# Two spaces of 128 bytes in SBUF that move the weights and all that lies behind them

**Profiler page.** One profiled execution on the slowest core, in us unless ns is written; L12 is line 12 of the kernel. 1 busy time (PEld: TensorE's weight loads), 2 busy tenths in 40 slices (PEclk: granted clock), 3 DMA queues, 4 the chain that ended last, 5 costly groups with the idle time before them and its releaser, 6 DMA issues.

```text
span 897.1 us, 14951 instructions
## 1 busy us (share of the span) xinstructions
PE 889.7 (99%) x4726; PEld 792.0 (88%) x4726; DVE 573.3 (64%) x1575; ACT 348.3 (39%) x800; POOL 253.6 (28%) x379
## 2 busy tenths in 40 slices
PE   8999999999999999999999999999999999999997
PEld 7888888888888888998998998999999999999997
DVE  6555444444357535677777777777677677786786
ACT  5444343333234323434434424434334334334333
POOL 1010010010110004524515515425425335245240
PEclk9999999999999999999999999999999999999999
DMA  6978676999662564656756756757657667667664
GB/s 238 308 265 287 212 252 198 305 337 281 200 192 102 173 211 145 184 180 191 232 159 194 243 159 202 214 163 229 200 168 228 181 178 222 191 182 220 188 202 152
DMA packets 105604, 187.71 MB, mean 209 GB/s; under 512 B 15926, under 2 KB 66870, under 8 KB 105526
## 3 DMA queue, kind: packets, MB, share of 16 engines
q1 hardware_dynamic: 105526, 186.76, 67.6%
HBM read 143.20 MB, written 49.81 MB: 215 GB/s over the span
## 4 chain that ended last, share of the span: by engine, by line
PE 96%; DMA 1%; POOL 1%; SPq 1%; issue 0%; DVE 0%; ACT 0%; DVEq 0%; POOLq 0%
PE ps_o L1406 28%; PE ps_d L1432 19%; PE ps_w L1440 13%; PE ps_d L1440 10%; PE ps_s L1406 9%; PE ps_o L1453 5%; PE ps_d L1447 4%; PE ps_o L1464 3%; PE ps_s L1470 1%; PE ps_w L1447 1%; DMA chunk_a_raw<-mov 1%; PE ps_o L1497 1%; PE ps_s L1480 0%; DMA mdraw<-t 0%; PE ps_s L1485 0%
## 5 line engine op out<-in xcount | busy, mean ns | idle before, releaser
L1041 DVE TENSOR_TENSOR stat_lo<-stat_raw,stat_hi 128x1024 fp32r<-128x1024 f32 (+1 forms) x127 | 145.1, 1143 | 28.0 <-ACT stat_hi L772 24.9
L772 ACT ACTIVATE stat_hi<-stat_raw 128x1024 fp32r<-128x1024 f32 (+1 forms) x127 | 116.9, 933 | 20.3 <-POOL stat_raw L656 7.1
L1432 PE MATMUL ps_d<-w_hi,stat_hi 128*128 128x512 f32 x256 | 103.4, 404 | 0.0
L1432 PE MATMUL ps_d<-w_lo,stat_hi 128*128 128x512 f32 x256 | 101.1, 395 | 0.0
L1432 PE MATMUL ps_d<-w_hi,stat_lo 128*128 128x512 f32 x256 | 100.8, 394 | 0.0
L1406 PE MATMUL ps_o<-chunk_a_hi,stat_hi 128*128 128x512 f32 x216 | 84.4, 391 | 1.1 <-DVE chunk_a_lo L1041 1.1
L1406 PE MATMUL ps_o<-chunk_a_lo,stat_hi 128*128 128x512 f32 x216 | 84.0, 389 | 0.0
L1406 PE MATMUL ps_o<-chunk_a_hi,stat_lo 128*128 128x512 f32 x216 | 84.0, 389 | 0.0
L656 POOL TENSOR_TENSOR stat_raw<-stat_raw,ident 128x128 f32<-128x128 f32 x40 | 22.1, 553 | 184.1 <-DMA stat_raw<-stat 184.1
L681 POOL CAST w_hi<-mdraw 128x512 fp32r<-128x512 f32 x32 | 25.9, 808 | 156.6 <-DMA mdraw<-t 153.9
L1406 PE MATMUL ps_o<-chunk_b_hi,stat_hi 128*128 128x512 f32 x152 | 59.1, 389 | 0.0
(11 more groups left out here) (223 smaller groups left out, 2281.1 us busy)
## 6 DMA issues: line engine op xcount, KB each, us to landing
up<-tu SPq DMA_DIRECT2D x124, 256.0 KB, 4.5
stat_raw<-stat SPq DMA_DIRECT2D x59, 512.0 KB, 4.3
mdraw<-t SPq DMA_DIRECT2D x128, 208.0 KB, 3.2
stat_raw<-x SPq DMA_DIRECT2D x32, 512.0 KB, 3.4
out<-outb SPq DMA_DIRECT2D x30, 512.0 KB, 5.0
t<-md_a SPq DMA_DIRECT2D x16, 576.0 KB, 5.8
rows_raw<-x SPq DMA_DIRECT2D x32, 256.0 KB, 3.9
chunk_a_raw<-mov SPq DMA_DIRECT2D x24, 256.0 KB, 5.7
```

The costliest lines, as they stand in the source:

```text
L772: return nc.scalar.activation(dst, src, ACT.Copy)
L1041: return nc.vector.tensor_tensor(out=dst, in0=src, in1=rounded.bitcast(F32), op=ALU.subtract)
L1432: last = nc.tensor.matmul(plain_bank(t)[:, 0:WCOLS], rows[a][:, k, :], w[c][:, k, :], start=k == 0 and m == 0, stop=k == KB - 1 and m == l ...
```

**Timings so far.**

| | before |
|---|---|
| median of the runs, us | 899.71 |
| the profiled execution's own time, us | 898.93 |
| its span, us | 897.1 |
| TensorE matmul busy | 889.7 us, 99% |
| VectorE busy | 573.3 us, 64% |
| ScalarE busy | 348.3 us, 39% |
| GpSimd busy | 253.6 us, 28% |
| granted TensorE clock | 1.0 |
| TensorE's share of the chain that ended last | 96% |
| plain products, high by high, 256 of them | 103.4 us busy, mean 404 ns |

**Computes.**

```python
def reference(x, ids...):
    # x: (64, 64, 1024)
    x = x + L0(x)   # base x W^T, plus 2 * top-2 gated low-rank experts (8 experts, rank 16)
    x = x + L1(x)   # einsum('bct,bcd->bdt', x, weights[condition]): mixes the 64 tokens of a batch element
    x = x + L2(x)   # einsum(x, B[id]) then A[id], rank 16, 64 adapters
    x = x + L3(x)   # x W + b, plus 2 * (x A[id]) B[id], rank 16, 32 adapters
    return x
```

**Modification.** A space of 32 fp32 columns (128 bytes a partition) is declared ahead of the weights, another behind T4, ahead of the hole and the ring. The gap ahead of the chunks grows by the same 128 bytes. To make room, the scratch that the program reserves for dynamically described DMAs is set to 1,024.

```diff
+        EVEN = 32
+        sb("even_w", [P, EVEN])
+
         with ExitStack() as stages:
             md_a = stages.enter_context(nc.sbuf_tensor("md_a", [P, PER, 2 * ROW], F32R))
             md_b = stages.enter_context(nc.sbuf_tensor("md_b", [P, PER, 2 * ROW], F32R))
         mdst = [md_a, md_b, md_a]
         HALF_W = [P, HALF_KB, SH]
         kept_bytes = 2 * (KB * WCOLS + 3 * HALF_KB * SH) * 4
-        gap_bytes = 8 * HALF_KB * SH * 4 - 2 * KB * HALF * 4
+        gap_bytes = 8 * HALF_KB * SH * 4 + EVEN * 4 - 2 * KB * HALF * 4
         assert 0 <= gap_bytes and 2 * PER * 2 * ROW * 4 <= kept_bytes + gap_bytes
...
         T4raw, T4 = split_pair("T4", HALF_W)
+        sb("even_chunks", [P, EVEN])
...
-    nc = bacc.Bacc("TRN2", target_bir_lowering=False, num_devices=1)
+    nc = bacc.Bacc("TRN2", target_bir_lowering=False, num_devices=1, dynamic_dma_scratch_size=1024)
```

**Forecast.** TensorE was taken to bound the kernel wherever the change acts. From 899.7 us, 5.2 for plain and 0.5 for Winograd products came off, giving 894.0; with some possibly lost at helpers, 894.5 us was forecast, range 891.5 to 899.3.

**Effect.** Run time stayed within half a per cent, down by 0.17%.

| | before | after |
|---|---|---|
| median, us | 899.21 (898.22 to 900.35, 21 runs) | 897.6 (896.26 to 899.15, 21 runs) |
| span of the profiled execution, us | 897.1 | 895.9 |
| TensorE matmul busy, us | 889.7 | 888.3 |
| first plain product starts at, us | 340.41 | 339.88 |

The ratio of the two is 0.9983, with a 95% interval of 0.9976 to 0.9989. The kernel is faster by 1.6 us, or 0.17%; by the interval it is 1.0 to 2.2 us.

A forecast was written before the change was run, and what follows sets the result against it.

The forecast's parts named there:

- TensorE sets the time, and only addresses move: Wherever the change acts, TensorE is busy for all 100 us of both windows; nanoseconds on its products reach the end one for one.
- The distance between w and the ring slows the plain products: Plain products from 340.41 us: 233.3 ns apart with w 128 bytes off the ring's residue, against 225.7 for chunk products.
- The chunk blocks had the ring's residue already: Weights' stage: chunk blocks share the ring's residue before and after; their 443 products, 225.7 ns apart, price the aligned pace.
- All 768 plain products give back the difference, 5.2 us: Plain products, three groups of 256: at the chunk pace they give back 5.8 us, taken as 5.2 us given about 232.2 ns later.
- The Winograd products stay within 2 us, 0.5 us gained: 1,344 Winograd products: mean stays within 1.5 ns, 2 us either way; likeliest 0.5 us gained as B11_hi reaches the ring's residue.
- The strongest way to a slower kernel: Plain pace has another cause and stays, Winograd mean rises 3 ns, end about 903.7 us; slower by over 0.2% given 0.09.

**Why the prediction was right in its direction and wrong in its size.**

The forecast was 894.5 us, of which 5.2 us less than before for the plain products (the 768 products of x with w) and 0.5 us less for the Winograd products. The kernel went from 899.21 to 897.6 us.

**The main cause.** TensorE's products with 512 moving columns run 226.7 ns apart when the moving block lies a multiple of 256 bytes from the stationary one, and about 232 ns apart at the old 128 bytes off. But the faster pace comes only once they have settled. Until then they are about 231 ns apart. After other products settling takes five to ten products, and a break starts it anew. The plain products come in groups of 6 to 24 with Winograd products, transposes and rank products between, so only 161 of their 768 distances came to the settled pace. The plain products took 180.06 us where they had taken 181.08.

**TensorE sets the time, and only addresses move: right.** TensorE is busy for all of the 100 us from 500 to 600 us, before and after, and what its products gained from the first plain product on (1.0 + 0.2 - 0.5 us) is what that stretch became shorter by, 0.7 us. The smaller scratch for dynamic DMAs alone left the time at 898.96 us beside 899.09.

**The distance between w and the ring slows the plain products: right.** The 24 plain products of the first tile came from 233.3 ns to 226.6 ns apart. With the space ahead of the weights left out, so that every tile lay 128 bytes lower but at the same distances, their pattern stayed the same and the kernel took 898.12 us. With w moved by a further 256 bytes against the ring it stayed too, and the kernel took 897.78 us.

**The chunk blocks had the ring's residue already: right.** The chunk products, those of the weights' stage, are 226.7 ns apart in both traces. The price taken for them, 225.7 ns, was too low by 1 ns: it divided a window by the number of products that touch it, and those at the edges were counted whole. That alone took 0.8 us too much into the gain of 768 products. The sum has a slip besides: 768 times 232.2 less 225.7 ns is 5.0 us and not 5.2. With the true 226.7 ns it would have been 4.2 us.

**All 768 plain products give back the difference, 5.2 us: this is the step that failed.** They gave back 1.0 us. The price of the old pace was read from two stretches and held (232.2 ns over all 664 unbroken distances). What was taken for granted is that each product pays its price by itself, so that the pace of an unbroken stream of chunk products carries over to short groups. The mean of the unbroken distances fell by 2.0 ns, to 230.2, and not by 5.5. The 104 distances at breaks, which hold the rest, grew by 0.3 us. Single distances ahead of a transpose explain that: two of 420 and 560 ns, where before there was one of 355; the profile puts one wait there, of 0.2 us, down to VectorE. With the products of each pair's second tile left unbroken, and nothing changed in their addresses, that tile's mean fell from 230.0 to 228.8 ns, and 260 distances were settled instead of 161. So the breaks cost part of the gain. Busier helper engines do not explain it: in the fourth tile of the changed kernel VectorE was busy for 97% of the time beside ten products 231.5 ns apart and for 94% beside six products 226.7 ns apart.

**The Winograd products stay within 2 us, 0.5 us gained: right in size, but not by the reason given.** They gave 0.2 us; two operands' medians went from 328 and 320 ns to 324 and 324. The gain was expected from B11, whose high part comes to the ring's residue, and the distances at B11's products went from 31.6 to 31.7 us. That a small gain came all the same was luck. What was not foreseen are the experts' and mixing products, which took 0.5 us more, though the distance between their own operands did not change. The added time is no scatter: in the three kernels timed repeatedly with the space ahead of the ring, the experts' products took 48.3 to 48.6 us and the mixing products 50.6, in the two without it 47.9 and 50.4. They follow other products whose distances did change, and a pace that depends on what ran before would do this. It was not tried by itself.

**The sum and the chances.** 894.5 us was forecast and 897.6 measured, in the upper part of the range of 891.5 to 899.3. Of the chances the one for a change within 0.2% came true, which had been given 0.15. The strongest way to a slower kernel, a plain pace with another cause and Winograd products 3 ns slower, did not come about in either part.

**What stays open.** The timed difference is 1.0 to 2.2 us, and the traces explain 0.7 us of it from the first plain product on. Even that has some scatter: this stretch took 556.7 us before and 556.5 with the small scratch alone, 556.0 with the change, 556.2 with w a further 256 bytes off and 556.4 with the space ahead of the ring alone. The other 0.5 us between these two traces lies before that product. That start scatters between kernels whose weights' stage is the same work: 340.4 before, 340.1 with the small scratch alone, 339.9 with the change, 340.3 with w a further 256 bytes off, 340.5 with the space ahead of the ring alone. So it can't be put down to the change.

**What to carry to other kernels.**

Place a large moving operand a multiple of 256 bytes from the stationary operand that it meets; for settled 512-column products with fp32 operands that was worth 5.5 ns in 232 against 128 bytes off. Other distances than multiples of 128 bytes were not measured. Before counting the gain, look at how many such products run in a row: a pace read from an unbroken stream of hundreds held for a group of 24 here only after its first five or ten products. Read a pace from the distances between starts of a known number of products, not from the count of a window.

**What the runs showed of the hardware that was not expected.**

The distances between matmuls follow patterns that repeat from tile to tile almost to the nanosecond, and which pattern runs depends on what ran before. At 128 bytes off there were two: 229 and 237 ns in turn, mean 233, in the tile that follows the chunk products, and one of eight products between 228 and 241 ns, mean 232, in the next. At 0 and at 256 bytes off there was one settled pattern, 226 and 227 ns. It was reached after ten products behind Winograd or rank products, after five behind the experts' products, and after five behind a transpose in the middle of a group.

The Trainium skill, page "TensorE: Matmul & The Clock Gate", says in Part 2, under "Step-by-step: what each phase is for", that TensorE reads its moving and its stationary operand through two independent ports of SBUF, and gives 215.7 ns as measured between back-to-back matmuls of 512 columns. Here the settled pace was 226.7 ns at a granted clock of 1.00, with fp32 operands, and the pace followed the distance between the two operands' addresses. That suggests that in this kernel the two reads were not free of each other; what couples them no run here shows. The page "SBUF — State Buffer" of the Trainium skill says under "Who interferes with whom" that TensorE never waits on another engine's use of SBUF. The traces agree so far as they go: beside helpers about equally busy (VectorE 97% and 94%), products of one tile ran 231.5 ns apart and, once settled, 226.7 ns.
